# A fused attention and mixture-of-experts layer: token normalisations, square roots and routing weights in other places and on other engines

## The diff under test

On VectorE `early_extras`, which holds the two token normalisations (next batch in step 6, router in step 3), moves from in front of tile 5 to behind the turning of the first blocks, in front of tile 7. On GpSimd the inverse square root for the next batch moves from behind visit 3 of step 0 to behind visit 1 of step 3 (batches 1 to 6), and the router's from behind visit 2 of step 2 to behind visit 1, right behind the scatter that stands there. The product that makes the routing weights moves from VectorE (stage 12) to GpSimd, behind visit 3 of step 5, and in the expert phase to block 10; VectorE waits for it once in each `combine`. In the expert phase the 16 scatters of the last batch are laid one to a block, over blocks 8 to 23.

```diff
@@ -340,6 +340,10 @@
                     pool.nop(nofuse=True)
                 pool.wait_ge(ve2, n + 1)
                 pool.tensor_tensor(rstd[:, 1], var_eps[:, 1], minus_half[:], ALU.pow).then_inc(rstd2, 1)
+            elif stage_no == "weights":
+                pool.wait_ge(ei_rdy, n + 1)
+                pool.tensor_tensor(wt[:, n * TC:(n + 1) * TC, :], ev[:], einv[:].unsqueeze(2).broadcast_to([P, TC, TOP]),
+                                   ALU.mult).then_inc(wt_rdy, 1)
             elif stage_no == "copy":
                 if n == 0:
                     pool.wait_ge(ld_r, LD_R)
@@ -425,10 +429,6 @@
             elif stage_no == 11:
                 dve.wait_ge(es_rdy, n + 1)
                 dve.reciprocal(einv[:], esum[:]).then_inc(ei_rdy, 1)
-            elif stage_no == 12:
-                dve.wait_ge(ei_rdy, n + 1)
-                dve.tensor_tensor(wt[:, bass.ds(n * TC, TC), :], ev[:], einv[:].unsqueeze(2).broadcast_to([P, TC, TOP]),
-                                  ALU.mult).then_inc(wt_rdy, 1)
             elif stage_no == 13:
                 dve.wait_ge(rank_rdy, n + 1)
                 dve.tensor_tensor(free[:], route_bank(n)[:, 0:TC * NE].rearrange("p (c e) -> p c e", e=NE),
@@ -536,11 +536,11 @@
         PLAN_DVE_LATE = {(LAST - 1, NPR - 2): ("caps",), (LAST - 1, NPR - 1): (0,), (LAST, 0): (2,), (LAST, 1): (4,), (LAST, 2): (5,)}
         PLAN_PE = {(LAST - 1, NPR - 1): 0, (LAST, 0): 1, (LAST, 1): 2}
         ROUTE_DVE = {2: (0, 1, 2), 4: (7, 8, 9), 5: (15, 16)}
-        ROUTE_DVE_LATE = {3: (4, 5, 6), 4: (13, 14), 5: (10, 11, 12)}
+        ROUTE_DVE_LATE = {3: (4, 5, 6), 4: (13, 14), 5: (10, 11)}
         ROUTE_PE = {3: 0}
         ROUTE_PE_MID = {3: 1, 4: 2}
         ROUTE_ACT = {3: 0, 5: 1}
-        ROUTE_POOL = {(2, 2): ("rstd",), (3, 2): ("copy",)}
+        ROUTE_POOL = {(2, 1): ("rstd",), (3, 2): ("copy",), (5, 3): ("weights",)}
         SCATTER_AT = [(5, 0), (5, 1)] + [(i, v) for i in (6, 7, 8, 9) for v in range(3)] + [(10, 0), (10, 1)]
         LAST_SCATTERS = [(i, v) for i in (5, 6) for v in range(TC)] + [(7, 0)]
         assert len(SCATTER_AT) == SCATTERS and NPR == 8
@@ -602,10 +602,10 @@
 
         TAIL_PE = {6: 0, 7: 1, 9: 2}
         TAIL_ACT = {6: 0, 8: 1}
-        TAIL_DVE = {5: (3,), 7: (4, 5, 6), 8: (7, 8, 9), 9: (10, 11, 13, 14), 10: (12, 15, 16)}
+        TAIL_DVE = {5: (3,), 7: (4, 5, 6), 8: (7, 8, 9), 9: (10, 11, 13, 14), 10: (15, 16)}
         TAIL_POOL = {1: ("rstd",), 3: ("copy",)}
-        TAIL_POOL.update({8 + q: (2 * q, 2 * q + 1) for q in range(6)})
-        TAIL_POOL.update({14 + q: (12 + q,) for q in range(4)})
+        TAIL_POOL.update({8 + q: (q,) for q in range(SCATTERS)})
+        TAIL_POOL[10] = ("weights",) + TAIL_POOL[10]
         TAIL_PLAN_PE = {11: 0, 14: 1, 17: 2}
         TAIL_PLAN_DVE = {12: 0, 13: 1, 15: 2, 16: 3, 18: 4}
         PADS = 20
@@ -801,7 +801,7 @@
                     if b == 0 and i < NPR // 2:
                         a, h = v % 2, H // 2 + 2 * i + v // 2
                         pool.tensor_copy(far_strips(a, h, h + 1), far_bias(a, h, h + 1)).then_inc(far_late, 1)
-                    if (i, v) == ((4, 1) if b == 0 else (0, 3)) and b < LAST:
+                    if (i, v) == ((4, 1) if b == 0 else (3, 1)) and b < LAST:
                         rsqrt(b + 1)
                     for n, q in scatters_at(b, i, v):
                         route_pool(pool, n, q)
@@ -1109,6 +1109,7 @@
             def combine(n, k):
 
                 dve.wait_ge(ld_y[n % YB][k], 16 * (n // YB + 1))
+                dve.wait_ge(wt_rdy, n + 1)
                 for c in range(TC):
                     if k:
                         dve.wait_ge(summed, n * SUMS + (k - 1) * TC + c + 1)
@@ -1172,10 +1173,10 @@
                 scores(b, i, 1, 0)
                 scores(b, i, 1, 1)
                 reciprocal(b, i, 0)
-                early_extras(b, i)
                 scores(b, i, 2, 0)
                 scores(b, i, 2, 1)
                 turn_blocks(b, i, 0)
+                early_extras(b, i)
                 scores(b, i, 3, 0)
                 reciprocal(b, i, 1)
                 scores(b, i, 3, 1)
```

## The program it belongs to

```python
def reference(x, Wq, Wk, Wv, Wo, rel_bias, keys, w1, b1, w2, b2, rw, rb):
    h = layernorm(x)
    q, k, v = split_heads(h @ Wq), split_heads(h @ Wk), split_heads(h @ Wv)
    attn = softmax(einsum('bhqd,bhkd->bhqk', q, k) + compute_bias(rel_bias, S, S))
    x = x + merge_heads(einsum('bhqk,bhkd->bhqd', attn, v)) @ Wo
    h = layernorm(x)
    logits = -sum((h[:, :, None, :] - keys) ** 2, -1) + h @ rw.T + rb
    topv, topi = top_k(logits, 4)
    w = softmax(topv)                                   # the routing weights
    sel = gelu(h @ w1[topi] + b1[topi]) @ w2[topi] + b2[topi]
    return x + sum(w * sel, over the 4)
```

## The kernel as it stood

| | |
|---|---|
| time of the profiled execution | 1127.13 us |
| its span, first to last instruction | 1125.3 us |
| median of three runs (lowest, highest) | 1127.33 us (1123.17, 1129.73) |
| TensorE busy | 1060.3 us, 94% |
| VectorE busy | 860.5 us, 76% |
| ScalarE busy | 841.8 us, 75% |
| GpSimd busy | 682.5 us, 61% |
| mean granted TensorE clock | 0.988 of full speed |
| DMA | 193.27 MB, 172 GB/s over the span |

### One profiled run, no edit

How to read it: one execution, slowest core, us unless ns; L and a number is a source line. 1 busy time by engine, 2 the same in 40 slices (tenths; PEclk the granted TensorE clock), 3 DMA queues, 4 the chain that set the end, 5 groups by cost and what they waited for, 6 DMA issues and landing times.

```text
span 1125.3 us, 27427 instructions
## 1 busy us (share of the span) xinstructions
PE 1060.3 (94%) x8477; PEld 863.3 (77%) x8478; DVE 860.5 (76%) x2576; ACT 841.8 (75%) x2050; POOL 682.5 (61%) x882
## 2 busy tenths in 40 slices
PE   8899998999999999999999999999889999999994
PEld 4677776777677777767777776767679999999994
DVE  7688889888888888888888889898726544557775
ACT  6688777877787788778878877787757677776662
POOL 5554545774676467467656745764746777655553
PEclk9999999999999999999999999999999999999998
DMA  7676676665676566566656765786852733224552
GB/s 214 206 208 196 199 220 201 183 186 156 184 195 181 165 190 189 155 182 196 182 158 193 195 167 161 192 262 212 248 179 73 162 92 88 78 75 151 157 173 66
DMA packets 138223, 193.27 MB, mean 172 GB/s; under 512 B 19320, under 2 KB 110976, under 8 KB 138096
## 3 DMA queue, kind: packets, MB, share of 16 engines
q1 hardware_dynamic: 128944, 174.84, 55.3%
q0 software_dynamic: 9152, 16.88, 4.5%
HBM read 103.27 MB, written 90.33 MB: 172 GB/s over the span
## 4 chain that ended last, share of the span: by engine, by line
PE 73%; DVE 9%; DMA 8%; issue 4%; POOL 4%; SPq 1%; ACT 1%; DVEq 0%; POOLq 0%; ACTq 0%
PE bank L1416 12%; PE bank L1288 11%; PE bank L1325 9%; PE bank L1314 9%; PE bank L1302 6%; DVE shared L1020 4%; PE bank L1239 3%; PE bank L1403 3%; PE bank L1405 3%; PE bank L1404 3%; PE bank L1240 3%; PE bank L1241 3%; PE bank L1336 3%; POOL shared L795 3%; DMA pt_d<-pt_dram 2%
## 5 line engine op out<-in xcount | busy, mean ns | idle before, releaser
L795 POOL TENSOR_SCALAR shared<-shared,rinv 128x512 f32<-128x512 f32 x512 | 351.3, 697 | 266.8 <-DVE rinv L1026 264.4
L863 ACT ACTIVATE shared<-shared,nmax 128x512 f32<-128x512 f32 x512 | 367.3, 728 | 84.8 <-DVE nmax L1020 84.8
L1020 DVE CUSTOM_DVE_ANT_0 shared<-bank,shared 128x512 f32<-128x512 f32 x512 | 328.9, 679 | 83.0 <-issue 31.5
L830 POOL DMA_INDIRECT y_dram<-yb,home x158 | 160.3, 1015 | 94.1 <-issue 48.1
L1036 DVE STREAM_TRANSPOSE turned<-shared 128x512 f32<-128x512 f32 x256 | 166.2, 687 | 15.6 <-issue 13.5
L363 POOL DMA_INDIRECT xs_dram<-copies,slot x128 | 134.3, 1049 | 61.6 <-issue 48.1
L869 ACT ACTIVATE pt_e<-bank 128x512 f32<-128x512 f32 x256 | 146.5, 595 | 28.1 <-PE bank L1302 27.3
L1302 PE MATMUL bank<-idn,shared 128*128 128x128 f32 x1024 | 139.6, 277 | 17.6 <-DVE nmax L1020 17.5
L1416 PE MATMUL bank<-shared,act_h 128*128 x1264 | 154.1, 275 | 1.7 <-ACT act_h L895 0.9
L1416 PEld LDWEIGHTS bank<-shared,act_h 128*128 128x128 f32 x1264 | 148.0, 192 | 2.2 <-issue 2.2
L1302 PEld LDWEIGHTS bank<-idn,shared 128*128 128x128 f32 x1024 | 112.5, 141 | 44.3 <-issue 27.1
(11 more groups left out here) (154 smaller groups left out, 1901.3 us busy)
## 6 DMA issues: line engine op xcount, KB each, us to landing
pt_dram<-turned SPq DMA_DIRECT2D x512, 128.0 KB
pt_d<-pt_dram SPq DMA_DIRECT2D x128, 512.0 KB, 4.2
xb<-xs_dram SPq DMA_DIRECT2D x79, 129.0 KB, 2.1
shared<-in_experts SPq DMA_DIRECT2D x16, 514.0 KB
shared<-y_dram SPq DMA_DIRECT2D x32, 256.0 KB, 4.6
shared<-roll_dram SPq DMA_DIRECT2D x4, 768.0 KB, 9.1
y_dram<-yb,home POOLq DMA_INDIRECT x158
xs_dram<-pad_sb SPq DMA_DIRECT2D x17, 129.0 KB, 2.3
```

What stands on the lines that cost most here:

```text
L795: pool.tensor_scalar(tile, tile, rinv[:, 2 * v + hh:2 * v + hh + 1], 1.0, ALU.mult, ALU.mult)\
L830: pool.indirect_dma_start(y_dram, bass.IndirectOffsetOnAxis(ap=home[:, j, c:c + 1], axis=0), yb[:, j, c, :], None, bounds_check=last_row, ...
L863: act.activation(prob[:, v, hh, :], prob[:, v, hh, :], ACT.Exp, bias=nmax[:, n:n + 1], scale=-1.0, accum_out=rsum[:, n:n + 1]).then_inc(ex ...
L1020: dve.tensor_tensor_reduce(prob[:, v, hh, :], score_bank(v, hh)[:], strips[:, 2 * i + hh, v * P:v * P + S], -1.0, BIG, ALU.add, ALU.min, n ...
```

## Measured

Faster: a run takes 2.7% less time than it did.

The changed kernel takes 1096.86 us (median of 9 runs, 1094.85 to 1102.28) against 1127.82 for the kernel before (10 runs, 1123.17 to 1129.78). The ratio is 0.9732, 95% interval 0.9714 to 0.975: 31 us or 2.7% faster. The profiled execution took 1094.70 us, its span is 1092.9 and its mean granted clock 0.992; that of before took 1127.13, so the two traces differ by 32.4 us.

A forecast was written before the change was run, and what follows sets the result against it. It took TensorE, busy almost throughout, as the bound, with time to win in attention steps 1, 3 and 6. Terms: 11.0 + 14.0 + 2.2 + 2.7 - 0.2 - 0.3 = 29.4 us off 1127.1, so 1098 us; range 1093 to 1111.

The forecast's parts named there:

- Step 3: Attention step with the router's normalisation; moving it behind the first turning cuts 14.79 to about 13.1 us, gaining 11.0 us.
- Step 6, batches 2 to 6: Attention step with the next batch's normalisation; moved pieces and product cut it to about 12.1 us, gaining 14.0 us.
- 0.9 us of cover is left: In step 6, step 5's transposed blocks land about 497.4, TensorE wants them at 498.35; the thinnest cover.
- Step 6 of batches 0 and 1: The same attention step in the first two batches: 1.1 us gained each, 2.2 in all; batch 7 loses 0.2.
- Step 1: Attention step 0.55 us too long; moving the next batch's square root gains 0.55 x 5 = 2.7 us.
- The router's square root: Moved from step 2 visit 2 to visit 1, behind the last scatter; starts 2.4 to 3.3 us after it, nothing lost.
- The expert phase: After attention: last batch's scatters one to a block, added wait ahead of combining; 0.3 us lost for all.
- The cover of 3 us at block 32: Expert phase: last scatter lands at 935.7, SyncE holds the rows until then, TensorE turns that block at 941.21; nothing lost.
- a wait in step 6 for a DMA of more than 0.3 us: Sign of being wrong: in attention step 6 TensorE waits for a DMA by more than 0.3 us.
- New waits: Rival: slow product, long pieces, late transposed blocks or router's wait; two of them cost 12 us, 1110 us; chance 0.24.
- VectorE did not become the bound: Rival that VectorE becomes the bound, so TensorE's gains in steps 3 and 6 wait: 10 us gained, 1117; chance 0.06.
- The router's wait: Rival: waiting for the scatter holds GpSimd's pairs in batches 2 to 7; 13 us, 1111; slower than before, chance 0.03.

The follow-up runs named there:

- e6: The changed kernel with a superfluous one-input sum on VectorE where the routing weights' product stood; 1098.42 us, ratio 0.974.
- e7: The changed kernel with the next batch's square root back behind the last visit of step 0; 1100.77 us, ratio 0.9762.
- e4: The kernel before with only the routing weights' product moved to GpSimd; 1119.5 us, ratio 0.9932.
- e8: The changed kernel with the router's square root back behind visit 2 of step 2; 1093.84 us, ratio 0.9713.
- e11: The changed kernel with GpSimd making the routing weights' product five times, four into an unused tile; 1099.7 us, ratio 0.9754.
- e9: The changed kernel with the first two scatters of a batch one visit later, in step 5; 1095.62 us, ratio 0.9731.
- e10: The changed kernel with the edits of e8 and e9 together; 1093.54 us, ratio 0.9724.
- e12: The changed kernel with the last batch's scatters two to a block again, over blocks 8 to 17, as before; 1094.64 us, ratio 0.9726.
- e3: The kernel before with only the token normalisations moved behind the turning of the first blocks; 1107.46 us, ratio 0.9829.
- e5: The changed kernel with the routing weights' product back on VectorE; 1103.38 us, ratio 0.98.

## Afterwards

### Why the prediction was right, and where it was not

It said 1098 us, 29.4 less than before; the profiled times differ by 32.4, the medians by 31.0. By its own steps:

**Step 3: 11.0 predicted, 10.5 measured.** The pieces take 1.07 us (1.05), L1315 starts at 8.50 (8.5), the step is 13.25 long (13.1). The 0.15 that the prediction left as loss is not there: the chain is TensorE's own throughout. Its own work is longer than the sum of the rows said, by 0.15 us up to L1315 and by 0.14 behind it, around the logits. Batches 3 to 6 gain 1.53 each (1.7), batch 1 1.43 (1.6), batch 2 0.96 (1.1). Batch 7 gains 2.00 (1.5), but mostly for another reason: its granted clock is 1.00 in this execution and 0.90 in that of before, and TensorE is busy 13.54 us instead of 15.14. e6 and e7, at 0.90, have 17.10 and 16.96. At 1.00 with pieces and root in their old places the step takes 16.08 (e4), so the change itself brings about 0.75 there, and the clock the rest.

**Step 6, batches 2 to 6: 14.0 predicted, 12.6 measured.** The mechanism held: product 0.20 us (0.25), tile 7 at 478.44 + 0.68, L1315 at 8.58 (8.5). What missed is the step on the transposed blocks, "0.9 us of cover is left". It took a landing time of 4.2 us, the page's median, for both reads of the step. That median is of the first reads alone (4.3 in batch 4). The page leaves out the second, which is the one that comes last, as a few of the updates of its semaphore are missing from the trace; in step 6 of batches 2 to 6 all sixteen are there, and by the last of them the second read of the kernel before landed after 4.6, 4.5, 4.9, 4.6 and 5.5 us. In batch 4 that is at 498.1, so the cover was 0.3 us and not 0.9. In the changed kernel the second takes 5.2, 5.1, 5.6, 5.2 and 5.4 us; in batch 4, from 475.78, it is 5.63, the cover is gone, and the step is 12.2 to 12.7 long instead of 12.1. Others for a second read: 5.38 and 5.48 in e8, where TensorE waited too, and 5.2 in e11, in step 6 of batch 4.

"The change moves neither the turning nor the transfers" was true of these blocks, but the change moves the next ones, whose writes begin 6.85 us into the step and no longer at 9.76. From 9 to 11 us into step 6 of batch 4 the last two columns, share of the DMA engines and GB/s, show what the read has beside it, before and then after:

```profile
497.08:499.08 2.00, 2.00 (x14) 1.68 (x12) 2.00 (x7) 2.00 (x6) 0.42 (x1) 1.00 0.33 93
```

```profile
479.70:481.70 2.00, 1.68 (x17) 1.05 (x14) 2.00 (x6) 2.00 (x6) 1.83 (x3) 1.00 0.79 260
```

With the reads 1.2 us earlier (e9), step 6 is the predicted 12.1 in all five batches, a gain of 14.35. Of the 1.8 us between the two, about 1.3 are the reads: in the changed kernel L1326 starts 0.2 to 0.5 us later behind L1315 than its 1.75 in four of the five batches. The other 0.4 to 0.5 are tile 7, behind which L1315 starts at 8.55 to 8.60 instead of 8.50. So it is shown that the reads were late and that this goes when they start earlier. The second read landed later than the first already before; that it takes 0.6 us more still in four of the five batches came with the change. Whether the writes do that stays open: no run moved the writes alone.

**Step 6 of batches 0 and 1: 2.2 predicted, 1.6 measured; batch 7: -0.2 predicted, +0.7 measured.** These steps lie beside the loading of the experts or of the start, and batches 0 and 1 vary from one execution to the next: they end at 208.9 us in the changed kernel, and between 209.3 and 211.9 in e8, e9, e10 and e12, which are nearly the same there.

**Step 1: 2.7 predicted, 3.1 measured** in batches 2 to 6, 0.55 each and 0.89 in batch 6. e7 gives 2.8 of it back.

**The router's square root: no loss in batches 2 to 6, as predicted.** It starts 2.5 to 3.1 us behind the scatter (2.4 to 3.3) and TensorE doesn't wait for it. But the prediction costed the move against nothing, and e8 shows what it brings: nothing in five batches, and in batch 7, where the landing takes 5.5 us, about 1 us lost. At the same clock of 1.00 and with the pieces in the new place, step 3 of batch 7 is 14.46, 14.37 and 13.33 with the root in the old place (e3, e8, e10) and 15.33, 15.54, 14.87, 15.03 and 14.64 in the new (changed, e5, e9, e11, e12). That ordering is of eight single profiles. The prediction said "there the pairs wait" and was right in that; it should have asked whether the move is worth making. The scatter that meets the moved pieces in step 6, which the prediction expected to be held by them, starts ahead of them (476.68 against 477.45 in batch 4) and took 1.07 us beside two of them, against a median of 1.05: it was hardly held.

**The expert phase: -0.3 predicted, nothing measured** up to block 32, by the trace and by e12. The cover of 3 us at block 32 was over-sized: the rows leave 3.1 us ahead and need 2.1 to land, so about 1.0 is left. The prediction let SyncE go on 2.3 us behind the last scatter's issue; it was 3.9. Another 1.1 us come between the start of the last step of attention and block 4.

**The rest.** The terms that the prediction named sum to 28.5 us in the two traces (10.5 + 12.6 + 1.6 + 0.7 + 3.1). The other 3.9 it had not forecast: 1.1 ahead of block 4 (35.6 us before, 34.5 after, and 34.3 to 36.8 in the other kernels), 0.6 in step 2 of batch 2, and most of the remainder in batches 0 and 1, where a single execution is no evidence. So part of the closeness is luck: step 6 brought 1.4 us less than forecast, some 1.3 of step 3's 10.5 are the clock in batch 7, and 3.9 came unforeseen. Of its own signs of being wrong one appeared, a wait in step 6 for a DMA of more than 0.3 us (0.52 in batch 4).

**The rivals.** New waits did come, but of 1.8 us and not 12. VectorE did not become the bound: it is busy 11.88 of step 6's 12.72 us, and steps 1 and 3 run without idle time of TensorE. The router's wait, which was to make it slower, stayed at 2.5 to 3.1 us outside batch 7.

By the ratios the pieces are worth 19.8 us, the product 7.7, the next batch's root 3.4, the router's root and the tail nothing that can be measured; the sum is 30.9, the whole 31. With intervals of 2 to 5 us to each part that fits parts that simply add up, but does not prove it. Inside step 6 they do meet: alone the product gives 0.94 us of its 1.54, as the pieces slide back beside GpSimd.

### What to carry to other kernels

An instruction's length depends on who works beside it: look for the same operation elsewhere in the trace (0.16 us against 1.54 for one product, 1.07 against 2.49 for four pieces) before blaming its size, and move it to where the other engine waits anyway. Where an engine gets faster, ask what it will now send earlier, and what transfer that will meet: a median landing time from the page need not be that of the transfer that comes last (here 4.2 against 4.5 to 5.5 us). Of a bundle of moves take each back once; one here bought nothing and, by eight single profiles, cost a microsecond where DMA is slow, and another bought nothing and used up most of an 18 us lead.

### What the runs showed of the hardware

- A VectorE product of 128x16 with two inputs that by the rows began 0.15 us ahead of GpSimd's pair was held until that pair was done, 1.54 us, in all seven places of attention; a reduction with one input in the same place took 0.17 us. As the product began, GpSimd was at the end of issuing a scatter; such an issue alone did not hold it in the expert phase (0.16 us). The Trainium skill (SBUF — State Buffer, Who interferes with whom) says that an operation with two inputs contends with GpSimd's reads and that a reduction never does, and the rows agree. It also says that the first to issue gets the shared pair; here, by the starts of the rows, the product issued first and was the one held, and the measurement decides.
- VectorE's pieces of 128x128 get in between GpSimd's tiles rather than behind them all: four in 2.01 to 2.49 us beside GpSimd's tiles, 1.07 without them. The same with an accumulated sum take 0.40 each, beside GpSimd or not.
- On GpSimd a product of 128x16 takes 0.20 us, and four in a row 0.72; a power of 128x4 takes 1.04.
- Of two reads of 512 KB issued behind each other in step 6 of batches 2 to 6, the first landed after 4.0 to 4.5 us (before, e9), the second after 4.5 to 5.5 (before), 4.4 to 4.9 (e9, issued earlier) and 5.1 to 5.6 (changed).
- Step 3 of batch 7 has a granted clock of 0.90 in three of the profiles and 1.00 in the others; with the pieces in the new place it is 17.0 to 17.1 us long at 0.90 and 13.3 to 15.5 at 1.00. What decides it was not tried.
